# A head's sums in one accumulator of 99 columns a tile: three products of 66 columns, one pass

**Profiler page.** One profiled execution on the slowest core, in us unless ns is written; L12 is line 12 of the kernel. 1 busy time (PEld: TensorE's weight loads), 2 busy tenths in 40 slices (PEclk: granted clock), 3 DMA queues, 4 the chain that ended last, 5 costly groups with the idle time before them and its releaser, 6 DMA issues.

```text
span 1093.2 us, 33872 instructions
## 1 busy us (share of the span) xinstructions
PE 1037.5 (95%) x14620; PEld 868.6 (79%) x14620; DVE 849.8 (78%) x1457; ACT 688.7 (63%) x728; POOL 119.2 (11%) x179
## 2 busy tenths in 40 slices
PE   4998989999999999998889999999999999999997
PEld 4866989999999999973466777878778777876775
DVE  5759799999999999967878756677667667674664
ACT  3739799999999999945533035565555565553000
POOL 4000000000000000011100012111211211210730
PEclk9989999999999999998999999999999999999999
DMA  9960112131131113139571227777777777777851
GB/s 257 108 154 1 42 41 102 58 80 41 42 80 54 67 42 79 42 69 276 126 242 50 99 80 246 254 238 243 244 231 233 239 242 248 253 239 241 247 177 39
DMA packets 97894, 159.66 MB, mean 146 GB/s; under 512 B 38720, under 2 KB 38720, under 8 KB 95680
## 3 DMA queue, kind: packets, MB, share of 16 engines
q1 hardware_dynamic: 89520, 133.88, 38.1%
q0 software_dynamic: 8224, 23.60, 10.1%
HBM read 140.55 MB, written 21.10 MB: 148 GB/s over the span
## 4 chain that ended last, share of the span: by engine, by line
PE 64%; DVE 17%; ACT 10%; issue 5%; DMA 2%; SPq 1%; DVEq 0%
PE p_gate_up L1411 20%; PE p_expert_gate_up L1411 10%; PE p_down L1435 9%; ACT over L674 7%; PE acc_later L883 5%; PE p_expert_down L1411 5%; PE acc_later L886 3%; DVE own L784 3%; DVE pick L806 3%; PE p_y L1001 2%; PE p_b L265 2%; PE p_x_turned L1445 2%; DVE pick L811 2%; PE acc_first L883 2%; DMA xn_rows<-rows 1%
## 5 line engine op out<-in xcount | busy, mean ns | idle before, releaser
L674 ACT ACTIVATE over<-a_row,neg_b 128x2048 int8<-128x2048 f32 x172 | 332.4, 1998 | 0.0
L1411 PE MATMUL p_gate_up<-x_parts,w_shared_parts 128*128 128x256 f16 x2112 | 245.7, 273 | 2.6 <-issue 2.5
L883 PE MATMUL acc_later<-g,pick 128*128 128x132 f16 x2560 | 235.7, 221 | 3.3 <-DVE pick L806 3.3
L883 PEld LDWEIGHTS acc_later<-g,pick 128*128 128x128 fp8e4 x2560 | 233.3, 99 | 3.4 <-DVE pick L806 3.4
L886 PE MATMUL acc_later<-g,mask 128*128 128x66 f16 x2560 | 235.3, 197 | 0.0
L1411 PEld LDWEIGHTS p_gate_up<-x_parts,w_shared_parts 128*128 128x128 f16 x2112 | 205.1, 98 | 36.8 <-issue 3.0
L886 PEld LDWEIGHTS acc_later<-g,mask 128*128 128x128 fp8e4 x2560 | 232.9, 98 | 0.0
L883 PE MATMUL acc_first<-g,pick 128*128 128x132 f16 x1536 | 145.6, 222 | 5.9 <-DVE pick L806 4.3
L1554 ACT ACTIVATE silu<-p_gate_up 128x256 f32<-128x256 f32 x88 | 33.7, 383 | 184.6 <-PE p_gate_up L1411 184.5
L883 PEld LDWEIGHTS acc_first<-g,pick 128*128 128x128 fp8e4 x1536 | 140.2, 99 | 9.0 <-DVE pick L806 6.3
L886 PE MATMUL acc_first<-g,mask 128*128 128x66 f16 x1536 | 144.6, 197 | 0.0
(11 more groups left out here) (201 smaller groups left out, 1284.6 us busy)
## 6 DMA issues: line engine op xcount, KB each, us to landing
w_raw<-in_w_gate_up SPq DMA_DIRECT2D x43, 1024.0 KB, 5.7
w_raw<-in_w_down SPq DMA_DIRECT2D x42, 512.0 KB, 5.8
a_row<-a_rows SPq DMA_DIRECT2D x16, 1024.0 KB, 4.9
y_rows<-y_out SPq DMA_DIRECT2D x40, 256.0 KB, 5.7
w_raw<-in_w_shared SPq DMA_DIRECT2D x11, 768.0 KB, 5.7
x<-in_x SPq DMA_DIRECT2D x8, 1024.0 KB, 8.4
mask<-in_adj_t POOLq DMA_DIRECT2D x16, 256.0 KB, 19.9
xn_rows<-rows SPq DMA_DIRECT2D x16, 256.0 KB, 2.6
```

The source lines that it names most:

```text
L674: act.activation(over[o % OVER][:], a_row[h % 2][:], ACT.Sign, scale=-1.0, bias=keep["neg_b"][:, h * T + j:h * T + j + 1]).then_inc(over_r ...
L883: of_pick = pe.matmul(out, pick[j % RING][:, t * P:(t + 1) * P].bitcast(F8), operands[:, j, 0:2 * GW], start=(j == 0 and r == 0), stop=Fal ...
L1411: mm = pe.matmul(out_ap, lhs(a, c), rhs(b, c), start=(n == 0), stop=(n == 3 * count - 1))
```

**Timings so far.**

| what | value |
|---|---|
| time, median of 3 runs | 1096.05 us (1094.54 to 1098.07) |
| the profiled execution's own time, its span | 1094.98 us, 1093.2 us |
| busy in the span: TensorE, its weight loads, VectorE, ScalarE | 1037.5, 868.6, 849.8, 688.7 us |
| busy from 250 to 300 us: TensorE, loads, VectorE, ScalarE | 49.90, 49.59, 48.67, 50.00 us of 50 |
| TensorE's granted clock, mean; from 130 to 160 us; from 160 to 450 us | 0.987; 0.94; 1.00 of full |
| heads: pick's products, 132 columns, and the mask's, 66 columns | 4096 and 4096, a weight load with each |
| the 256 one-column products of the column sums, a load with each | from 63.6 to 71.0 us |
| ScalarE's wait for acc_later, 115 to 190 us: total, times, longest | 7.6 us, 3, 6.0 us |
| TensorE's idle time just before products of pick, all heads | 3.3 us (acc_later), 5.9 us (acc_first) |

**Reference program.**

```python
seq = (x @ W_seq).reshape(N, H, DH)                      # N 2048, H 16, DH 32
scores = score1[:, :, None] + score2[:, None, :]         # a_i + b_j, for each head
scores = leaky_relu(scores, negative_slope=0.2)
scores = scores + (1.0 - adj)[None, :, :] * MASK_VAL
attn = softmax(scores, axis=-1)
hidden = einsum('hij,jhd->ihd', attn, seq).reshape(N, D_IN)
x = x + elu(hidden @ W_out + b_out)                      # x was layer-normed ahead of this
x = x + ffn(layernorm(x))                                # shared expert and 16 routed ones, top 2
```

**Patch.** The accumulator of a tile has 99 columns in place of 132: 33 for the upper sign and 66 for the lower one. The product of pick is made in two, one with the high and one with the low operand, both of 66 columns, added in the same columns 0 to 65. The mask's product goes into columns 33 to 98, its high part onto the lower sign's columns and its low part beside them. Four tiles now fit a bank, so 16 tiles take 4 banks and the whole accumulator exists twice. TensorE goes once over a head's 16 operands, all 16 tiles for each; only the last head is split in two halves of tiles for j 8 to 15. ScalarE copies the 33 low columns alone, VectorE adds to them once, and reads the upper sign's sums and counts straight from PSUM; the scaling is done in two operations, of 32 columns each. For the first head TensorE no longer waits inside the head for the last columns of seq to be saved, but ahead of the second head.

```diff
@@ -10,10 +10,10 @@
 KC = D // P
 GW = 2 * (DH + 1)
 G_COLS = 3 * GW
-PER_BANK = 3
-FIRST = 2 * PER_BANK
-LATER_BANKS = 4
-LEAD = T // 2
+AW = 3 * (DH + 1)
+PER_BANK = 4
+ACC_BANKS = T // PER_BANK
+HALF = T // 2
 STATS_GROUP = 4
 SPREAD_AT, INVERT_AT, ROOT_AT = [3, 7], [4, 8], [3, 7]
 ROWS_GROUP, ROWS_LAG = 4, 1
@@ -25,8 +25,8 @@
 HARD = [[2, 5, 7, 10, 12, 14], [2, 5, 8, 11, 14], [2, 5, 8, 11, 14], [2, 5, 8, 11, 14]]
 PER_GROUP = P // DH
 
-HIGH_EVEN_AT, COPY_LATER_AT, COPY_FIRST_AT, HIGH_AT = 1, 2, 4, 6
-OPERAND_AT, FOLD_LATER_AT, LOW_EVEN_AT, FOLD_FIRST_AT, COUNTS_AT, LOW_AT = 1, 4, 5, 7, 8, 11
+HIGH_EVEN_AT, COPY_AT, HIGH_AT = 1, 4, 6
+OPERAND_AT, LOW_EVEN_AT, FOLD_AT, COUNTS_AT, LOW_AT = 1, 5, 7, 8, 11
 ROUTE_LAG = 4
 HIGH_LAG = 2
 SPLIT_AFTER = [3, 5, 7, 9]
...
@@ -549,8 +549,7 @@
     g32, sums, even, staged = keep["g32"], keep["sums"], keep["even"], keep["staged"]
     heads_t, fac = keep["heads_t"], keep["fac"]
     pick = [sb(f"pick{r}", [P, N], U8) for r in range(RING)]
-    acc_first = [ps(f"acc_first{q}", [P, FIRST // PER_BANK, 512], F32) for q in range(2)]
-    acc_later = ps("acc_later", [P, LATER_BANKS, 512], F32)
+    acc = [ps(f"acc{q}", [P, ACC_BANKS, 512], F32) for q in range(2)]
 
     weighted = sem("weighted")
     high_ready = sem("high_ready")
...
@@ -581,15 +579,21 @@
     def hard_before(h):
         return sum(len(HARD[k % 4]) for k in range(h))
 
-    def half_of(banks, s):
-
-        return banks[:, :, 0:PER_BANK * 2 * GW].rearrange("p b (r s c) -> p b r s c", s=2, c=GW)[:, :, :, s, :]
-
     def by_bank(a):
+
         return a.rearrange("p (b r) c -> p b r c", r=PER_BANK)
 
-    sums_first = by_bank(sums[:, 0:FIRST, :])
-    sums_later = by_bank(sums[:, FIRST:FIRST + PER_BANK * LATER_BANKS, :])
+    def columns(h, tiles, lo, hi):
+
+        banks = acc[h % 2][:, tiles[0] // PER_BANK:tiles[1] // PER_BANK, 0:PER_BANK * AW]
+        return banks.rearrange("p b (r c) -> p b r c", c=AW)[:, :, :, lo:hi]
+
+    def upper_of(tiles):
+
+        return by_bank(sums[:, tiles[0]:tiles[1], 0:DH])
+
+    def lower_of(tiles):
+        return by_bank(sums[:, tiles[0]:tiles[1], DH + 1:GW])
 
     def staged_part(h, tiles, r):
         lo, hi = tiles
@@ -637,16 +641,11 @@
             act.wait_ge(weighted, (h + 1) * 4)
             act.activation(g[h % 2][:, :, 0:GW], g32[:], ACT.Copy).then_inc(high_ready, 1)
 
-        def copy_later(h):
-            act.wait_ge(later_summed, h + 1)
-
+        def copy_low(h, tiles, done):
+
+            act.wait_ge(summed, done)
             wait_from(act, even_ready, h)
-            act.activation(sums_later, half_of(acc_later, 1), ACT.Copy).then_inc(later_copied, 1)
-
-        def copy_first(h):
-            act.wait_ge(first_summed, h + 1)
-            wait_from(act, even_ready, h)
-            act.activation(sums_first, half_of(acc_first[h % 2], 1), ACT.Copy).then_inc(first_copied, 1)
+            act.activation(lower_of(tiles), columns(h, tiles, GW, AW), ACT.Copy).then_inc(copied, 1)
 
         def high_even(h, tiles, ready):
             lo, hi = tiles
@@ -675,10 +674,8 @@
                                bias=keep["neg_b"][:, h * T + j:h * T + j + 1]).then_inc(over_ready, 1)
                 if n == HIGH_EVEN_AT and h > 1:
                     high_even(h - 2, all_tiles, h - 1)
-                if n == COPY_LATER_AT and h > 0:
-                    copy_later(h - 1)
-                if n == COPY_FIRST_AT and h > 0:
-                    copy_first(h - 1)
+                if n == COPY_AT and h > 0:
+                    copy_low(h - 1, all_tiles, h)
                 if n == HIGH_AT and h + 1 < H:
                     high_part(h + 1)
                 if h == 0 and n < T - FINISH_LATE:
@@ -686,9 +683,9 @@
                 if n == HIGH_AT and h == 1:
                     split_out()
         high_even(H - 2, all_tiles, H - 1)
-        copy_first(H - 1)
+        copy_low(H - 1, firsts, H)
         high_even(H - 1, firsts, H)
-        copy_later(H - 1)
+        copy_low(H - 1, laters, H + 1)
         high_even(H - 1, laters, H + 1)
 
     def vector(dve):
@@ -719,54 +716,61 @@
                               g[q][:, :, 0:2 * GW].rearrange("p t (s c) -> p t s c", s=2)[:, :, :, DH + 1:GW],
                               -1.0, None, ALU.mult).then_inc(g_ready, 1)
 
-        def fold_later(h):
-
-            dve.wait_ge(later_copied, h + 1)
-            dve.tensor_tensor(sums_later, sums_later, half_of(acc_later, 0), ALU.add).then_inc(later_read, 1)
-
-        def fold_first(h):
-            dve.wait_ge(first_copied, h + 1)
-            dve.tensor_tensor(sums_first, sums_first, half_of(acc_first[h % 2], 0), ALU.add).then_inc(first_read, 1)
-
-        def sides(tiles):
+        def fold(h, tiles, done):
+
+            dve.wait_ge(copied, done)
+            dve.tensor_tensor(lower_of(tiles), lower_of(tiles), columns(h, tiles, DH + 1, GW), ALU.add)\
+               .then_inc(lower_summed, 1)
+
+        def weigh_upper_count(h, tiles):
             lo, hi = tiles
-            return sums[:, lo:hi, :].rearrange("p t (s c) -> p t s c", s=2)
-
-        def weigh_counts(h, tiles, done):
+            out = keep["counts"][:, lo:hi, 0:1]
+            dve.tensor_tensor(by_bank(out), columns(h, tiles, DH, DH + 1),
+                              by_bank(fac[:, h * T + lo:h * T + hi, 0:1]), ALU.mult).then_inc(folded, 1)
+
+        def weigh_lower_count(h, tiles, done):
             lo, hi = tiles
-            dve.tensor_tensor(keep["counts"][:, lo:hi, :], sides(tiles)[:, :, :, DH],
-                              fac[:, h * T + lo:h * T + hi, :], ALU.mult).then_inc(folded, 1)
-
-        def add_counts(tiles, done):
+            dve.wait_ge(lower_summed, done)
+            dve.tensor_tensor(keep["counts"][:, lo:hi, 1], sums[:, lo:hi, GW - 1],
+                              fac[:, h * T + lo:h * T + hi, 1], ALU.mult).then_inc(folded, 1)
+
+        def add_counts(tiles, steps):
             lo, hi = tiles
-            dve.wait_ge(folded, done + 1)
+            dve.wait_ge(folded, steps + 2)
             dve.tensor_tensor(keep["count"][:, lo:hi], keep["counts"][:, lo:hi, 0], keep["counts"][:, lo:hi, 1],
                               ALU.subtract).then_inc(folded, 1)
 
-        def invert_count(tiles, done):
+        def invert_count(tiles, steps):
             lo, hi = tiles
-            dve.wait_ge(folded, done + 2)
+            dve.wait_ge(folded, steps + 3)
             dve.reciprocal(keep["count"][:, lo:hi], keep["count"][:, lo:hi]).then_inc(folded, 1)
 
-        def divide_factors(h, tiles, done):
+        def divide_factors(h, tiles, steps):
             lo, hi = tiles
-            dve.wait_ge(folded, done + 3)
+            dve.wait_ge(folded, steps + 4)
             dve.tensor_tensor(keep["counts"][:, lo:hi, :], fac[:, h * T + lo:h * T + hi, :],
                               keep["count"][:, lo:hi].unsqueeze(2).broadcast_to([P, hi - lo, 2]),
                               ALU.mult).then_inc(folded, 1)
 
-        def weigh_sums(tiles, done):
+        def weigh_upper(h, tiles, steps):
             lo, hi = tiles
-            dve.wait_ge(folded, done + 4)
-            part = sides(tiles)[:, :, :, 0:DH]
-            dve.tensor_tensor(part, part, keep["counts"][:, lo:hi, :].unsqueeze(3).broadcast_to([P, hi - lo, 2, DH]),
+            dve.wait_ge(folded, steps + 5)
+            upper = keep["counts"][:, lo:hi, 0:1].broadcast_to([P, hi - lo, DH])
+            dve.tensor_tensor(upper_of(tiles), columns(h, tiles, 0, DH), by_bank(upper), ALU.mult).then_inc(acc_read, 1)
+
+        def weigh_lower(tiles, steps):
+            lo, hi = tiles
+            dve.wait_ge(folded, steps + 5)
+            part = sums[:, lo:hi, DH + 1:GW - 1]
+            dve.tensor_tensor(part, part, keep["counts"][:, lo:hi, 1:2].broadcast_to([P, hi - lo, DH]),
                               ALU.mult).then_inc(folded, 1)
 
-        def join_sides(h, tiles, done):
+        def join_sides(h, tiles, done, steps):
             lo, hi = tiles
-            dve.wait_ge(folded, done + 5)
+            dve.wait_ge(folded, steps + 6)
+            dve.wait_ge(acc_read, done)
             dve.wait_ge(even_low, h)
-            dve.tensor_tensor(even[:, lo:hi, :], sides(tiles)[:, :, 0, 0:DH], sides(tiles)[:, :, 1, 0:DH],
+            dve.tensor_tensor(even[:, lo:hi, :], sums[:, lo:hi, 0:DH], sums[:, lo:hi, DH + 1:GW - 1],
                               ALU.subtract).then_inc(even_ready, 1)
 
         def low_even(h, tiles, ready):
...
@@ -837,27 +837,26 @@
                     if j == COUNTS_AT + 3:
                         divide_factors(h - 1, all_tiles, steps)
                     if j == COUNTS_AT + 4:
-                        weigh_sums(all_tiles, steps)
+                        weigh_upper(h - 1, all_tiles, steps)
                     if j == COUNTS_AT + 5:
-                        join_sides(h - 1, all_tiles, steps)
+                        weigh_lower(all_tiles, steps)
+                    if j == COUNTS_AT + 6:
```

(114 more changed lines are left out.)

**Effect.** Run time went up by 1.4%.

The changed kernel takes 1111.39 us (median of 4 runs, 1108.09 to 1115.68), the kernel before 1096.07 us beside it: a ratio of 1.0141, with a 95% interval of 1.0103 to 1.0179, or 15.3 us more. The profiled execution took 1115.68 us (span 1113.9 us), the longest of the four and 4.3 us above their median.

The account below looks back on a forecast made before the run. The prediction took TensorE to bound the heads: 16.4 us more work, less 8 us of idle time won back and 2 us of the first head's wait, about +6 us. It forecast 1102 us, range 1094 to 1110.

Parts of the forecast that it names:

- The direction: Sign forecast for the whole kernel: slower, chance 0.63, against 0.18 for the same and 0.19 for faster.
- the pace of TensorE: In the heads, three products of 66 columns need about 94 ns a tile, a head 24.1 us.
- the 16.4 us of the sum: Added TensorE work in 16 heads from one more product and weight load per tile.
- The rival on the faster side: Third product reuses weights, costing only 29 ns; tile takes 87 to 90 ns, kernel near 1089 us; faster had chance 0.19.
- Its price of 29 ns: Pace of a weight load, from 256 one-column products, each with a load, in 7.4 us.
- the credit for fewer stalls: In the heads, lighter ScalarE and VectorE win back 8 us at most; the first head's wait gives perhaps 2 us.
- the first head's wait: ScalarE's 6.0 us wait for the first head's acc_later should mostly vanish, worth perhaps 2 us.
- The give-back: TensorE's idle time of about 0.5 us a head, won back through lighter ScalarE and VectorE: 8 us at most.
- 23.54 us a head: Period of the heads before the change, from four heads at 169.02 to 263.25 us in the chain of waits.
- The credit of 10 us: Savings taken off the added work: 8 us of TensorE idle time and 2 us of the first head's wait.

**Why the prediction was wrong.**

The direction was right, slower, but the size was not: 6 us were forecast, 1102 us within 1094 to 1110, and 15.3 us came, 1111.39 us.

**The main cause is the third product of each tile.** With the split of the 132-column product in two put alone into the kernel before, the time went from 1097.97 to 1113.98 us (+16.0 us, ratio 1.0155, 1.0124 to 1.0186). With the split alone taken out of the changed kernel, it fell from 1111.39 to 1080.93 us. It costs in two ways, in the pace of TensorE and in its waits for instructions.

**First, the pace of TensorE: foreseen, and right.** The prediction forecast 94 ns a tile in place of 90, as if each product cost about 4 ns beside its columns. Measured are 94.0 ns (15 tiles from 299.84 to 301.25 us), and 90.0 ns again with the split taken out. Over 4,096 tiles that is the 16.4 us of the sum. The rival on the faster side, a third product that reuses the loaded weights and makes the tile 87 to 90 ns, did not come: it has a weight load of its own and costs 31 ns like any other. Its price of 29 ns was also read too high, as the 7.4 us of the 256 one-column products hold 1.5 us of idle time and, from 67.8 us on, a stretch at half the clock; the first 138 of them start 25 ns apart (63.6 to 67.0 us). The Trainium skill, page "TensorE: Matmul & The Clock Gate", section "Wait — 56ns, not 53.3ns?", has columns / 2.4 + 2.5 ns from start to start at full clock for products that follow one another. By it, as an estimate, a tile would take 90.0 ns with three products and 87.5 ns with two; the traces show 4.0 and 2.5 ns more, so the measured rows decide.

**Second, TensorE outruns its own instructions: not foreseen.** With 4,096 more products and loads, the blocks of its instructions are used up every 4.0 us and no longer every 5.9 us. They come by DMA, and a head's row of scores or a transpose of four heads' results delays a block by some 2.7 us. The kernel before has that delay too (a block 2.6 us late at 217.0 us), but not the loss. The changed one stops 8 times between 160 and 462 us, 11.6 us in all, at those transfers that stand where a block falls due. With the transposes of the first three groups of heads left out of the changed kernel, the three stops behind them vanished, and it took 1104.82 us; with most of the rows of scores left out as well, 1098.39 us. That is 13.0 us less in all, though two of the eight stops are not, or not wholly, taken out by it: they stand behind loads of x. In the traces the heads' part shrank by 13.2 us, from 400.5 to 387.3 us. Some 10.3 us of it are stops by the chain of waits, and 1.7 us a stretch at half the clock behind the stop of 420 us; that the stop brought it on isn't shown. The Trainium skill, page "Runtime: NRT & Kernel Launch", section "Instruction fetch mechanics", has the instructions arrive in blocks of 16 KiB or 256 instructions; the 8,192 more instructions and the 31 more blocks of this trace agree. It calls the cost mostly hidden. That holds at the pace of before, and not here.

**The step that failed is the credit for fewer stalls.** The prediction took off 8 us for idle time of TensorE that the lighter ScalarE and VectorE would give back, and 2 us for the first head's wait, and put nothing for stops that the denser stream would bring. The give-back itself was undersized. Over the heads TensorE took 386.4 us (91.7 to 478.1 us) where 4,096 tiles at 90.0 ns are 368.6 us, so 17.8 us were lost to stalls and to a granted clock of 0.96 and 0.94 from 90 to 160 us. The prediction read 23.54 us a head from two rows of the chain that give 23.56 us, which changes nothing; but those rows lie behind the first two heads, where most of the loss stands (some 10.7 us up to 160 us, where 1,278 products at 45 ns take 57.5 of 68.3 us). With the split taken out of the changed kernel TensorE took 369.3 us, at a clock of 1.00 from the start, so nearly all 17.8 us can be had. But with the split in, it took 400.5 us (91.9 to 492.4 us) where the tiles need 385.0 us: 15.5 us are lost again, 11.6 of them for want of instructions and some 1.7 at half the clock. The credit of 10 us turned out as 17.8 - 15.5 = 2.3 us, and 16.4 - 2.3 = 14.1 us is what the heads grew by.

**The rest is the joint behind the heads.** The output projection begins 0.7 us after the last product of the heads before, and 2.7 us after it now: +2.0 us. The last head's first part is now 8 tiles, not 6, and the second part 8, not 10, so less work of TensorE (6.0 us, 64 tiles at 94 ns, in place of 7.2 us, 80 at 90) hides the first part's steps and its transpose, and these take some 0.8 us longer. The profile names VectorE's scaling as what the projection waited for; but the kernel has the projection wait for the head before the last there, whose scaling was long done, and the first part's transpose landed at 494.9 us, 0.2 us ahead of the projection. All this was only read from the two traces. Together 14.1 + 2.0 = 16.1 us. The two profiled executions differ by 20.7 us in span; the other 4.4 us or so lie behind, in code that the change leaves alone, at a granted clock of 0.93 from 500 to 600 us in place of 0.96. The medians differ by 15.3 us.

**What could have been seen beforehand.** The page of before shows 117 blocks of instructions on their own queue, and its trace shows one of them 2.6 us late behind a row of scores. TensorE had no gap from it at 5.9 us a block; a stream 1.5 times as dense was the warning. The gaps of TensorE before, near 223, 317 and 411 us, 0.7 us each, do recur with the transposes, but they are of another kind. The trace puts them down to VectorE's pick:

```profile
223.75 0.23 PE L883 MATMUL acc_first<-g,pick 128*128 128x132 f16 x1 [0.51 <-DVE pick L806]
```

**What to carry to other kernels.**

Splitting a short product in two keeps the columns and is still not free: 4.0 ns of TensorE for each split here, and some 3 ns more in stops (13.0 us over 4,096 splits), because six instructions a tile in place of four drain the instruction stream. Where TensorE sets the pace, count its instructions per microsecond, and look in the trace of before how late its blocks of instructions start behind large DMA transfers, even where no gap follows yet; a denser stream makes the same delay a stop. And judge the parts of a change apart: here one part was worth -17.0 us and the other cost 30.5 us on top of it. The same split cost only 16.0 us in the kernel before, where 7.5 us of its stops show, not 11.6; what makes up the rest of that difference wasn't separated.

**What was not expected of the hardware.**

- Blocks of instructions share the DMA engines with data. While 1 MB of rows or of a transpose was under way, the block that fell due started 2.7 us late, and at a block per 4.0 us (some 255 instructions of TensorE, six in 94 ns) this ended in stops of 1.0 to 2.1 us. At 5.9 us a block a delay of 2.6 us left no gap.
- Two products in a row with the same weights (128 x 128, 66 columns) still came with a load each and took 31.3 ns, just like those with new weights.
- The clock granted to TensorE was 0.96 from 90 to 130 us and 0.94 from 130 to 160 us in the two kernels that go over the operands in four pieces, where it had idle times of up to 3.3 us in the first heads, and 1.00 in the four that go over them in one pass.
